# The second half of the transposed h kept in PSUM, in unused columns of the recurrence bank

### What is the reference?

```python
# x: (32, 512, 512) f32, cond: (32, 512), all weights 512 x 512
ys = cond / sqrt(512)
d = rsqrt((ys * ys) @ (W0 * W0) + 1e-8)
x = x + ((x * ys[:, None, :]) @ W0) * d[:, None, :]
xw = x @ Wx + b
h = cond
for t in range(512):
    h = tanh(xw[:, t] + h @ Wh)
    hs[:, t] = h
out = x + hs
```

### What does the change do?

For the steps that split h, the transpose of the second part writes to columns 256 to 319 of the PSUM bank z[t % 2] in place of the SBUF tensor `h_t`. ScalarE reads it from there for `h_hi`, and VectorE for `h_lo`. The first part, and both parts in the steps before the split begins, stay in `h_t`.

```diff
+        def h_last(t):
+            return z[t % 2][:, 256:256 + PC * B]
...
             def h_high(n, t):
                 i = split_at(n, t)
                 act.wait_ge(h_turned, PARTS * (STEPS * n + t + 2))
-                nc.scalar.activation(h_hi[:, i % 2], h_t[:, t, NC - PC:NC], ACT.Copy, scale=2.0 ** H_UP).then_inc(h_hi_done, 1)
+                nc.scalar.activation(h_hi[:, i % 2].rearrange("p c b -> p (c b)"), h_last(t), ACT.Copy, scale=2.0 ** H_UP).then_inc(h_hi_done, 1)
...
             def h_low(n, t):
                 i = split_at(n, t)
                 dve.wait_ge(h_hi_done, i + 1)
-                nc.vector.scalar_tensor_tensor(h_lo[:, i % 2], h_t[:, t, NC - PC:NC], 2.0 ** H_UP, h_hi[:, i % 2],
+                nc.vector.scalar_tensor_tensor(h_lo[:, i % 2].rearrange("p c b -> p (c b)"), h_last(t), 2.0 ** H_UP,
+                                               h_hi[:, i % 2].rearrange("p c b -> p (c b)"),
                                                ALU.mult, ALU.subtract).then_inc(h_lo_done, 1)
...
                         row = 128 * (t % QT) + PW * part
-                        nc.vector.transpose(h_t[:, t, PC * part:PC * part + PC].rearrange("p c b -> p (c b)"),
-                                            h_rows(t // QT)[:, row:row + PW]).then_inc(h_turned, 1)
+                        turned = h_t[:, t, PC * part:PC * part + PC].rearrange("p c b -> p (c b)")
+                        if part == PARTS - 1 and split_at(n, t) >= 0:
+                            turned = h_last(t)
+                        nc.vector.transpose(turned, h_rows(t // QT)[:, row:row + PW]).then_inc(h_turned, 1)
```

### What does the profiler show before the change?

One profiled execution on the slowest core, in us unless ns is written; L12 is line 12 of the kernel. 1 busy time (PEld: TensorE's weight loads), 2 busy tenths in 40 slices (PEclk: granted clock), 3 DMA queues, 4 the chain that ended last, 5 costly groups with the idle time before them and its releaser, 6 DMA issues. The chain is left out here.

```text
span 1220.6 us, 74703 instructions
## 1 busy us (share of the span) xinstructions
PE 1154.0 (95%) x32984; PEld 770.2 (63%) x32984; DVE 1004.2 (82%) x3316; ACT 696.8 (57%) x2017; POOL 770.9 (63%) x637
## 2 busy tenths in 40 slices
PE   9999999999999999999999999999999999999986
PEld 5578766666666666666666666666666666666664
DVE  6776788888888888888888888888888888888765
ACT  2545465655655665656556656656556556565654
POOL 1776765666765666755667656667656667556641
PEclk9999999999999999999999999999999999999999
DMA  9422222222222222222222222222222222211111
GB/s 196 73 59 64 69 59 56 64 56 64 64 59 53 67 58 66 60 59 57 57 64 66 62 55 64 55 65 64 60 51 61 68 62 60 61 30 39 38 36 41
DMA packets 148947, 75.16 MB, mean 62 GB/s; under 512 B 15884, under 2 KB 147088, under 8 KB 148624
## 3 DMA queue, kind: packets, MB, share of 16 engines
q1 hardware_dynamic: 147672, 69.16, 24.4%
q10 hardware_dynamic: 952, 1.23, 0.4%
HBM read 36.77 MB, written 33.55 MB: 58 GB/s over the span
## 5 line engine op out<-in xcount | busy, mean ns | idle before, releaser
L381 ACT ACTIVATE w_sb<-z,z_down 128x64 f32<-128x64 f32 x928 | 238.7, 308 | 248.1 <-PE z L1023 245.7
L660 DVE SCALAR_TENSOR_TENSOR h_lo<-h_t,h_hi 128x64 f16<-128x64 f32 x464 | 250.1, 539 | 80.6 <-ACT h_hi L387 80.6
L737 DVE STREAM_TRANSPOSE h_t<-w_sb 128x64 f32<-128x64 f32 x1022 | 219.5, 240 | 117.7 <-ACT w_sb L381 82.0
L1023 PE MATMUL z<-w_sq,h_t 128*32 128x128 f32 x7424 | 290.1, 274 | 23.8 <-DVE h_t L737 23.1
L1023 PEld LDWEIGHTS z<-w_sq,h_t 128*32 128x32 f32 x7424 | 213.7, 110 | 134.0 <-issue 60.6
L491 POOL TENSOR_TENSOR x_t<-yd,x_t 128x512 f32<-128x512 f32 x128 | 164.4, 1285 | 167.5 <-DVE yd L694 167.4
L495 POOL TENSOR_TENSOR x_lo<-x_s,x_hi 128x512 f16<-128x512 f32 x124 | 144.3, 1164 | 178.0 <-ACT x_s L415 178.0
L515 POOL TENSOR_TENSOR o_r<-w_sb,xs 128x512 f32<-128x512 f32 x128 | 162.7, 1282 | 91.6 <-ACT w_sb L381 88.1
L953 PE MATMUL y_ps<-xs_hi,w_hi 128*32 128x512 f16 x2056 | 203.4, 379 | 0.1
L387 ACT ACTIVATE h_hi<-h_t 128x64 f16<-128x64 f32 x464 | 119.7, 258 | 146.6 <-DVE h_t L737 146.6
L953 PE MATMUL xw_ps<-x_lo,wx_hi 128*32 128x512 f16 (+2 forms) x2048 | 200.7, 372 | 0.2 <-issue 0.2
(11 more groups left out here) (105 smaller groups left out, 1650.3 us busy)
## 6 DMA issues: line engine op xcount, KB each, us to landing
out_dram<-o_r SPq DMA_DIRECT2D x508, 64.0 KB, 1.8
x_in<-in_x_dram SPq DMA_DIRECT2D x448, 64.0 KB, 2.1
x_in<-in_x_dram SPq DMA_DIRECT2D x12, 256.0 KB, 7.2
x_in<-in_x_dram SPq DMA_DIRECT2D x8, 128.0 KB, 3.6
w_sb<-in_L_cond_weight_dram ACTq DMA_DIRECT2D x4, 256.0 KB, 6.3
wx_sb<-in_L_cond_Wx_dram SPq DMA_DIRECT2D x4, 256.0 KB, 8.0
wh_sb<-in_L_cond_Wh_dram SPq DMA_DIRECT2D x4, 256.0 KB, 6.5
out_dram<-o_r SPq DMA_DIRECT2D x3, 48.0 KB
```

What stands on the lines that cost most here:

```text
L381: nc.scalar.activation(h_rows(t // QT)[:, row + at:row + at + PW], z[t % 2][:, at:at + PW], ACT.Tanh, scale=z_down[:, 0:1]).then_inc(h_don ...
L660: nc.vector.scalar_tensor_tensor(h_lo[:, i % 2], h_t[:, t, NC - PC:NC], 2.0 ** H_UP, h_hi[:, i % 2], ALU.mult, ALU.subtract).then_inc(h_lo ...
L737: nc.vector.transpose(h_t[:, t, PC * part:PC * part + PC].rearrange("p c b -> p (c b)"), h_rows(t // QT)[:, row:row + PW]).then_inc(h_turn ...
L1023: mm = nc.tensor.matmul(bank[G * j:G * j + G, 0:128], h, w[:, 128 * j:128 * j + 128], start=False, stop=last, skip_group_check=True)
```

### How fast was the old version?

| | |
|---|---|
| median of 3 runs | 1225.57 us (1224.98 to 1226.51) |
| profiled execution: its own time, its span | 1222.69 us, 1220.6 us |
| TensorE (PE) busy | 1154.0 us, 95% |
| VectorE (DVE) busy | 1004.2 us, 82% |
| GpSimd (POOL) busy | 770.9 us, 63% |
| ScalarE (ACT) busy | 696.8 us, 57% |
| granted clock of TensorE | 0.999 of full speed |

### What was predicted before the run?

The prediction took the loop of one recurrence step, not one engine, to bound the kernel; 37 us gained against about 7 us added, stated as about 31 us off 1225.6, gave 1194 us, between 1170 and 1220.

### Did it help?

Faster: a run takes 3.8% less time than it did.

The kernel takes 1179.15 us (median of 3 runs, 1176.08 to 1180.55) where it took 1225.57 us: a ratio of 0.9616, 95% interval 0.9584 to 0.9647, or 46 us less. The profiled execution took 1180.55 us with a span of 1178.5 us; the granted clock was 0.999, as before.

What follows compares the result with a forecast made beforehand.

Steps and rivals of the forecast that it cites:

- The source of the stretch: VectorE's h_lo operation: GpSimd holds it up when both inputs are in SBUF; with h in PSUM, near 250 ns, not 548.
- that leaves about 60 per cent of 62 us: 37 us gained: TensorE's weight-load wait for h_lo, about 62 us over 464 steps, counts only where the tanh waits for z.
- The cost of ScalarE's read: ScalarE's h_hi operation reading PSUM: may cost 50 ns more, counting in a third of the steps, about 7 us.
- The transpose into PSUM: VectorE's transpose of the second half, writing to PSUM: should cost no more than 30 ns extra.
- The way to the other side: h_lo's stretch has another source and stays; h_hi's 50 ns and the transpose's 30 ns add up: 1245 us; slower 0.10.

### Why was the prediction right, and which of its sizes were off?

The prediction was 1194 us (1170 to 1220) and faster; measured were 1179.15 us. The main cause of the gain is that VectorE's operation for h_lo no longer waits for GpSimd. Before, it had two inputs in SBUF and took 224 to 970 ns, 539 in the mean; with one input moved to PSUM it takes 224 to 227 ns.

- **The source of the stretch: right, and shown.** The prediction read it from two rows: h_lo spread over 224 to 970 ns, while an operation with one input in PSUM did not. With GpSimd's work cut from 771 to 217 us the unchanged operation took 224 to 227 ns too, and the kernels before and after then took 1159.16 and 1158.13 us. With the change in place but VectorE's input back in SBUF, h_lo took up to 1210 ns and the kernel 1225.87 us. The Trainium skill, page "SBUF — State Buffer", section "Who interferes with whom", says that a VectorE instruction with two SBUF inputs contends with a GpSimd instruction that reads SBUF. The same page of the Trainium skill, section "Summary: rules for kernel authors", says that the second of the two to issue blocks until the first is done. The trace agrees, and every GpSimd operation in it reads SBUF: all 316 of the 388 h_lo operations that took more than 0.3 us began while a GpSimd operation was under way and ended 0.06 to 0.11 us after it; one of them, begun at 618.59 us under an operation that ran from 618.19 to 619.46, ended at 619.54.
- **One step of the sum was mis-sized: "that leaves about 60 per cent of 62 us: 37 us gained".** With VectorE's input alone moved the kernel took 1182.72 us against 1226.72, 44 us less, or 71 per cent of the 62. Part of the miss is arithmetic: the share came from the row by which the tanh waited for z in 267 of 389 steps, and that is 69 per cent, or 43 us. (The terms as written, 37 less 7, also give 30 us off and not 31.) That 43 would have come so near to 44 is partly luck, for it takes the long operations as spread evenly over the steps, and they were not. Six of the 16 steps of a block (9 to 13 and 15) had h_lo at 0.83 to 0.96 us; all but one of TensorE's waits for h_lo, and 1.29 of the 1.38 us that a block became shorter, lie in them. In five of these six the tanh waited for z. The steps in which it did not were 1, 3, 5, 7 and 13, and in the first four h_lo had taken 0.51 us or less in the mean and TensorE, but for one wait, had not waited for it. So more than 69 per cent of the wait lay where an earlier z counts, and less than all of that was gained.
- **The mean is not what costs.** An extra VectorE instruction of 312 ns ahead of h_lo in every step of the new kernel cost 12 us, and one of 302 ns behind it the same. Extra 0.71 us in the six steps alone, ahead of h_lo, cost 23 us, and behind it 4 us, within the spread. h_lo has some slack in each step while TensorE works on the products ahead of it: in the mean of the six steps h_lo ended 0.94 us after h_hi before the change and TensorE waited 0.36 us; with the extra 0.71 us it ended 0.85 us after h_hi and TensorE waited 0.25 us; in the new kernel it ended 0.26 us after h_hi and TensorE did not wait. So, as an estimate from these three, what exceeds about 0.6 us becomes a wait of TensorE. Not all of that wait is paid in the end: 35.2 us of it in 397 steps, 41 us over 464, cost 23 us.
- **The cost of ScalarE's read had the wrong sign.** The prediction put 50 ns more on h_hi, 7 us in all, by taking the tanh from PSUM (308 ns) as the price of a read from PSUM. A copy of the same 64 columns took 258 ns from SBUF and 223 ns from PSUM, so the tanh's longer time was not the price of PSUM; which part of it costs the 85 ns between 308 and 223 is not shown. The 35 ns gained have no effect that these runs can resolve: with them, and with the transpose into PSUM, the kernel took 1179.15 us, without both 1182.72, with overlapping intervals. The Trainium skill, page "VectorE: DVE Perf Modes", section "The TRN2 errata — SBUF-src ops pay a fixed extra latency per instruction", gives ScalarE a fixed cost of 224 cycles from SBUF and 172 from PSUM; at the 1.2 GHz of the same table that is an estimate of 43 ns apart. The 35 ns here agree in sign and nearly in size.
- **The transpose into PSUM** was allowed 30 ns and put at nothing in the sum; it takes 258 ns against 244 into SBUF, 14 ns more. What that costs was not measured by itself, but the kernel with the transpose in PSUM and h_lo's input in SBUF took 1225.87 us against 1226.72.
- **The way to the other side**, a stretch of h_lo with another source, did not come about: the spread is gone at once when the input moves to PSUM, and also when GpSimd's operations are short.

What stays open: the last 21 us of the 46 were not brought back by a run that makes h_lo late by hand. The added instruction was 0.09 us a step too short, which is worth 15 us at most; whether a longer one would bring the rest back, or whether a part of the 46 us has another route (h_lo was also stretched to 0.51 us in some of the ten other steps), was not tried. And with GpSimd's operations cut short both kernels took 20 us less than the new kernel does, so they also cost time in a way that h_lo's inputs do not explain; its cause was not tested.

### What carries over to other kernels?

Look at the smallest, median and largest duration of a group before its mean: the same shape at 224 to 970 ns is waiting inside its own row, and the page books the wait as busy time. Compare the ends of the long ones with the ends of GpSimd's operations. If it is a VectorE operation with two SBUF inputs beside a busy GpSimd, moving one input to spare PSUM columns takes the wait away. Value it by where in the loop the long ones fall and by how far they exceed the slack of what waits for them, not by the mean.

### What did the runs show of the hardware?

- A VectorE operation on 128x64 elements took 224 ns at best with its float32 input in SBUF and 224 ns with it in PSUM: the source alone made no difference. The Trainium skill, page "VectorE: DVE Perf Modes", section "The TRN2 errata — SBUF-src ops pay a fixed extra latency per instruction", gives VectorE a fixed 58 cycles from SBUF and 120 from PSUM; at the 0.96 GHz of the same table that is an estimate of 65 ns apart. For this two-input operation the measurement decides, and it shows no difference.
- VectorE's operations with one SBUF input were not stretched beside GpSimd: the transposes of 64 columns took 195 to 248 ns in the kernel before, yd 676 to 693 ns.
- GpSimd was not slowed in a way that its rows show: its sum of yd and x_t, 512 columns, took 1280 ns in the median before and after.
- VectorE could write, and ScalarE and VectorE read, columns 256 to 319 of a PSUM bank while TensorE worked on the other z bank; the transpose paid 14 ns, and no new wait appeared.
- The record of a VectorE instruction that comes directly behind another is shorter and overlaps the other's: h_lo took 224 ns after a wait and 182 to 189 ns right behind another instruction.
